# Where the first batch's bulk loads stand in SyncE's queue, in a fused decoder layer

### Which function is being tuned?

```python
x = x + attn(layernorm(x), Wq, Wkv, Wo, bo)     # 16 heads, ALiBi, window mask, weighted queries
x = x + xattn(layernorm(x), ctx, ctx)           # 32 query heads, 8 key/value heads of 16
x = x + ffn(layernorm(x), gate_w, ..., w1, w2, w3, shared_gate, shared_up, shared_down)
# ffn: top 4 of 32 experts for each token, plus a shared expert
```

### What was edited?

The bulk loads (output weights, gate weights, residuals of batches 1 to 5, the slot table, the shared expert's weights) are issued behind the first batch's two shift rows, where they were issued behind its query rows. Batch 1's residual goes second among them and has a semaphore of its own. The two high query parts are sent on `q_hi`, and the low one on `q_split`. In body 0 VectorE, not GpSimd, makes the low query part and the third part of the cross keys. At the end of body 0 TensorE transposes the next batch's rows ahead of this batch's second normalised rows.

```diff
 def later_loads():
-    for dst, src in ((wo_s, wo), (gw_s[:], gw)):
-        go(dst, src.rearrange("(c p) n -> p c n", p=P), "w_in")
-    for b in range(1, RING):
+    go(wo_s, wo.rearrange("(c p) n -> p c n", p=P), "w_in")
+    go(tokens(1), rows[:, 2:4], "x1_in")
+    go(gw_s[:], gw.rearrange("(c p) n -> p c n", p=P), "w_in")
+    for b in range(2, RING):
         go(tokens(b), rows[:, 2 * b:2 * b + 2], "x_in")
     go(slot_table, c_slots, "init_out")
     sp.wait_ge(s["const_moved"], 1)
     for dst, src in ((sg_s, sg), (su_s, su), (sd_s, sd)):
         go(dst, src.rearrange("(c p) n -> p c n", p=P), "shared_in")
...
-    hold(sp, s["q_split"], k + 1)
-    for m, part in enumerate((qh, qh, ql)):
+    for m, part, signal in ((0, qh, "q_hi"), (1, qh, "q_hi"), (2, ql, "q_split")):
+        hold(sp, s[signal], k + 1)
         go(qs[m:SPLIT_ROWS:3].bitcast(F32), part.bitcast(F32), "qs_in")
-    if k == 0:
-        later_loads()
...
     go(qs[100:101].bitcast(F32), nmh[:].bitcast(F32), "shift_in")
     go(qs[101:102].bitcast(F32), nml[:].bitcast(F32), "shift_in")
+    if k == 0:
+        later_loads()
...
 # GpSimd
-if a:
+if a and x:
     pool.wait_ge(s["q_hi"], k + 1)
     nc.gpsimd.tensor_tensor(ql, qf, qh.bitcast(F32), ALU.subtract).then_inc(s["q_split"], 1)
-    if a and v == AT_CONTEXT + 6:
+    if a and x and v == AT_CONTEXT + 6:
         pool.wait_ge(s["c_mid"], k + 1)
         nc.gpsimd.tensor_tensor(kp[2], kr, kp[1], ALU.subtract).then_inc(s["c_split"], 1)
...
 # VectorE, body 0
 queries()
+dve.wait_ge(s["q_hi"], k + 1)
+v_.tensor_tensor(ql, qf, qh.bitcast(F32), ALU.subtract).then_inc(s["q_split"], 1)
 context_rem()
+dve.wait_ge(s["c_mid"], k + 1)
+v_.tensor_tensor(kp[2], kr, kp[1], ALU.subtract).then_inc(s["c_split"], 1)
...
 if k == 0:
-    dve.wait_ge(s["x_in"], RING * 16)
+    dve.wait_ge(s["x1_in"], 16)
+if k == 1:
+    dve.wait_ge(s["x_in"], RING * 16 - 16)
...
 # TensorE, body 0
-    pe.wait_ge(s["xn2"], k + 1)
-    transpose_norm(xn2, pt, "n_t")
     pe.wait_ge(s["xn1"], k + 2)
+    pe.wait_ge(s["ln2_stats"], k + 1)
     transpose_norm(xn1, qa, "x_t")
+    pe.wait_ge(s["xn2"], k + 1)
+    transpose_norm(xn2, pt, "n_t")
```

More of the change, by code:

```diff
@@ L260, in build @@
         xo_bank = [va[:, :], va[:, :], pt[:, :]]
-        names = """mats_in const_in ident_ready const_moved const_ready clear x_in wkv_in wq_in w_in shared_in ctx_in
+        names = """mats_in const_in ident_ready const_moved const_ready clear x_in x1_in wkv_in wq_in w_in shared_in ctx_in
             ln1_stats ln2_stats ln3_stats ln1_rstd ln2_rstd ln3_rstd ln1_shift ln3_shift xn1 xn2 xn3 abs_sum diag x_t xt_ready cw_t
@@ L1559, in _ @@
                 elif a:
+                    pe.wait_ge(s["xn1"], k + 2)
+                    pe.wait_ge(s["ln2_stats"], k + 1)
+                    transpose_norm(xn1, qa, "x_t")
                     pe.wait_ge(s["xn2"], k + 1)
                     transpose_norm(xn2, pt, "n_t")
-                    pe.wait_ge(s["xn1"], k + 2)
-                    transpose_norm(xn1, qa, "x_t")
                 if g:
```

### What does the profiler show before the change?

The page is one execution under the profiler, slowest core; times in us unless marked ns, Lnnn a source line. Parts: engine busy times, 40 slices in busy tenths (PEclk is TensorE's granted clock), DMA queues, the critical chain, the costliest instruction groups (busy, mean ns, idle before and its releaser), DMA issues.

```text
span 1031.9 us, 16245 instructions
## 1 busy us (share of the span) xinstructions
PE 913.8 (89%) x6168; PEld 555.8 (54%) x6168; DVE 567.6 (55%) x1284; ACT 347.4 (34%) x699; POOL 328.7 (32%) x322
## 2 busy tenths in 40 slices
PE   5457899899999999999999999989999899998980
PEld 4335545654864764674674575364677444444440
DVE  1234855886785785796688677575352122222220
ACT  4031046246336325416425524516300122222210
POOL 4001000220530351242152053033314155555774
PEclk9568679999999999999999999989999999999995
DMA  4812301400410510340240230081433599999652
GB/s 140 292 41 71 73 3 48 118 3 26 126 36 2 133 35 2 83 125 3 79 106 24 67 99 2 20 289 42 133 113 93 170 327 328 336 332 308 137 65 32
DMA packets 101920, 115.14 MB, mean 112 GB/s; under 512 B 12482, under 2 KB 80352, under 8 KB 101840
## 3 DMA queue, kind: packets, MB, share of 16 engines
q1 hardware_dynamic: 83908, 94.42, 29.7%
q0 software_dynamic: 14480, 16.55, 8.2%
q10 hardware_dynamic: 3456, 3.15, 1.2%
HBM read 70.90 MB, written 16.88 MB: 85 GB/s over the span
## 4 chain that ended last, share of the span: by engine, by line
PE 55%; DMA 16%; DVE 12%; issue 6%; ACT 5%; SPq 2%; POOL 2%; ACTq 0%; POOLq 0%; DVEq 0%
DMA out<-arena,half_ids 8%; PE qa L1483 6%; PE qx L1421 5%; PE vb L1432 5%; DVE mxx L1028 4%; DMA out<-res,half_ids 4%; PE qa L1279 4%; PE pt L1197 4%; ACT arena L637 4%; PE qa L1197 3%; PE qx L1365 3%; PE qa L1615 3%; DMA qs<-arena 2%; SPq L365 2%; PE qa L1313 2%
## 5 line engine op out<-in xcount | busy, mean ns | idle before, releaser
L1028 DVE TENSOR_REDUCE mxx<-qx 128x2 f32<-128x512 f32 x256 | 168.2, 686 | 43.5 <-PE qx L1365 40.2
L637 ACT ACTIVATE arena<-qx 128x512 f32<-128x512 f32 x256 | 146.2, 601 | 128.6 <-PE qx L1421 107.8
L637 ACT ACTIVATE arena<-qa 128x512 f32<-128x512 f32 (+2 forms) x125 | 67.4, 540 | 214.8 <-PE qa L1615 100.2
L491 POOL TENSOR_TENSOR rstd<-mv,power 128x2 f32<-128x2 f32 x24 | 17.2, 718 | 376.3 <-DVE mv L864 376.3
L1615 PE MATMUL qa<-arena 128*128 128x512 f32 x256 | 116.9, 600 | 1.1 <-ACT arena L637 1.1
L1365 PE MATMUL qx<-arena 96*128 96x256 bf16 x512 | 102.9, 290 | 14.1 <-DVE mxx L1028 9.7
L1421 PE MATMUL qx<-arena 98*128 98x512 bf16 x256 | 94.8, 392 | 6.9 <-ACT arena L637 2.9
L624 POOL DMA_INDIRECT out<-arena,half_ids x44 | 68.6, 1559 | 59.9 <-DMA out<-arena,half_ids 26.9
L1432 PE MATMUL vb<-arena 128*32 128x256 f32 x1024 | 82.5, 394 | 1.6 <-ACT arena L637 0.4
L1365 PEld LDWEIGHTS qx<-arena 96*128 96x128 bf16 x512 | 46.3, 101 | 57.5 <-DVE mxx L1028 26.3
L1155 DVE SCALAR_TENSOR_TENSOR arena<-arena,qa 128x256 f32<-128x256 f32 x32 | 13.5, 422 | 111.6 <-ACT arena L637 108.3
(11 more groups left out here) (201 smaller groups left out, 1580.2 us busy)
## 6 DMA issues: line engine op xcount, KB each, us to landing
arena<-in_L_ffn_w SPq DMA_DIRECT2D x96, 512.0 KB
qs<-arena SPq DMA_DIRECT2D x24, 384.0 KB
arena<-arena SPq DMA_DIRECT2D x72, 128.0 KB, 3.3
res<-in_x SPq DMA_DIRECT2D x8, 512.0 KB, 8.2
xnd<-arena SPq DMA_DIRECT2D x8, 512.0 KB
ks<-arena SPq DMA_DIRECT2D x48, 64.0 KB, 2.0
arena<-arena SPq DMA_DIRECT2D x48, 64.0 KB
arena<-arena ACTq DMA_DIRECT2D x24, 128.0 KB, 3.5
```

The source lines that it names most:

```text
L637: nc.scalar.activation(dst, src, func, **kw).then_inc(s[signal], 1)
L1028: v_.reduce_max(mxx[:, col:col + 3:2], xbank[v % 2].rearrange("p (h n) -> p h n", h=2), AX.X).then_inc(s["x_max"], 1)
```

### What were the times without the change?

| | before |
|---|---|
| median of 3 runs | 1028.26 us (1026.06 to 1032.23) |
| profiled execution | 1033.69 us, its span 1031.9 us |
| TensorE busy | 913.8 us (89% of the span) |
| VectorE busy | 567.6 us (55%) |
| ScalarE busy | 347.4 us (34%) |
| GpSimd busy | 328.7 us (32%) |

### What was predicted before the run?

The prediction took body 0's unoverlapped waits on SyncE's in-order queue as the bound: 5.1 us from the shift row plus 1.4 from the splits, almost nothing from transposes, gives 6.5 us, to 1021.8 us (range 1016 to 1027).

### What happened to the run time?

Run time went down by 1.0%.

| | before | after |
|---|---|---|
| median of 6 runs each | 1027.18 us (1024.74 to 1032.23) | 1017.29 us (1015.58 to 1020.14) |
| ratio, 95% interval | | 0.9896 (0.9875 to 0.9918) |
| profiled execution | 1033.69 us, span 1031.9 us | 1020.14 us, span 1018.3 us |

The medians differ by 9.9 us; by the ratio the gain is 10.7 us (1027.18 times 0.0104), and by its interval 8.4 to 12.8 us (0.0082 and 0.0125). The two spans differ by more, 13.6 us: the profiled execution of before was longer than any of its timed runs, and holds stops that the profiles of the other kernels don't have (they are shown at the end). The profiled execution of after is the longest of its six. So the amount is taken from the timed runs, and the place from body 0 of the traces.

What follows compares the result with a forecast made beforehand.

Steps and rivals of the forecast that it cites:

- the second shift row lands earlier: Body 0, SyncE's queue: with the bulk behind it, the row lands at 51.7 instead of 56.8 us, about 5.1 us gained.
- the splits: Body 0: low query part made on VectorE (0.97 us) instead of GpSimd (1.82), first two transfers not waiting; 1.4 us taken.
- the turned transposes: TensorE's next transposes put first: almost no gain, since its 5.95 us idle until VectorE has normalised the rows stays.
- body 0 keeps no other work to fill TensorE: First body: no earlier batch's cross-attention to overlap, so each wait there moves the kernel's end.
- what it gains is kept to the end: After body 0: later bodies follow as a chain, nothing starts by a fixed clock, so the 6.5 us reappears at the end.
- the two cases: Body 0 query parts: 0.9 us gained for the third transfer, up to 1.9 for the first two no longer waiting.
- batch 1's residual could come too late: VectorE after the first weighed head, wanted about 57.2 us: needing 15.5 us it lands at 64.5, costs 7.3; 1029 us.

Runs made afterwards that it cites:

- the filler: Kernel before plus 18 matrix products nobody reads (bf16, 128x512) in TensorE's wait for body 0's shift rows: 1027.96 us, ratio 1.0002 (0.9984 to 1.0019).

### Why the direction was right and the gain larger than forecast

The forecast was a gain of 6.5 us, to 1021.8 us (range 1016 to 1027): 5.1 us because the second shift row lands earlier, 1.4 us from the subtraction on VectorE and the earlier query parts ("the splits"), and almost nothing from the turned transposes. Measured were 1017.3 us, in the range, and a gain of 9.9 us between the medians, 10.7 us by the ratio.

The main cause is that two short transfers on the path of the first body were made earlier. The shift rows landed in 2.0 us instead of 6.0 and were issued 1.2 us sooner after their data was ready, because the bulk loads no longer stood before them; and the query parts went out 1.9 us sooner, because none of them waited for the subtraction on GpSimd. Measured one by one, the loads alone gave a ratio of 0.9938 (0.9918 to 0.9957) and the splits alone 0.9962 (0.9945 to 0.9980). Their product is 0.9900, and the whole change measured 0.9896 (0.9875 to 0.9918): 1017.3 us after 1027.2.

Point by point:

- That body 0 keeps no other work to fill TensorE, and that what it gains is kept to the end: right. From the first transposed score to the end of the bodies the time was 667.7 to 670.9 us in six kernels that entered it at 49.5 to 57.1 us. So it is kept to within some 3 us, and no closer than that.
- That the second shift row would land 5.1 us earlier with the bulk behind it: right. With the loads moved alone, the transposed scores came 26.47 us after the query product instead of 31.62, which is 5.15; the kernel was 6.4 us faster, with an interval of 4.4 to 8.4 that holds it. The Trainium skill, in "DMA: Bandwidth & Descriptors", section "Queues, rings and completion order", says that on each DMA engine descriptors are consumed in ring order. The trace agrees: the same 12 KB took 5.96 us behind the bulk and 2.00 without it.
- That the splits bring 1.4 us: the term of the sum that was mis-sized. Alone they measured 3.9 us (2.1 to 5.7). The forecast averaged the two cases, 0.9 us for the third transfer and 1.9 for the first two. In the trace all three go out 1.9 us earlier, because the low part (0.96 us on VectorE) is ready before SyncE comes to the third transfer. With the splits alone the transposed scores came 2.1 us earlier, so this much is shown in body 0, and it is the lower end of the interval. What the rest of the 3.9 us is stays open. The profiles have 1.70 us in the first expert, whose eight products took 3.67 us in all four kernels with the splits and 5.37 in those without them, at a granted clock of 1.00 and 0.57. Nothing in the change touches those products, so no sum over body 0 could hold this. But whether every timed run has it is not shown, and from there to the end the executions scatter by more (219.4 to 222.0 us with the splits, 221.6 to 226.5 without).
- That the transposes gain almost nothing: right. Alone they measured 0.9999 (0.9985 to 1.0012), and the change without them 0.9895, the ratio of the change.
- That batch 1's residual could come too late: it didn't, and VectorE began with it without a wait at 56.67 us. That was close: the forecast gave it 8 us to land, and it had 7.1, of which it needed 6.4 at least. With one semaphore for all five residuals VectorE stopped for 4.51 us and the kernel took 1022.6 us.

The sum as the profiles give it: the transposed scores come 31.62 us after VectorE's query product before and 24.59 after, which is 7.0 us in body 0 (5.15 from the loads, 1.9 from the splits); with the 1.7 us in the first expert, if they hold in every run, it is 8.7 in all. The interval of the change is 8.4 to 12.8 us. What lies between 8.7 and the 9.9 of the medians or the 10.7 of the ratio is within the scatter of the runs, and no place was found for it: the profiled execution of the change took 1020.1 us, the longest of six that begin at 1015.6.

A rival for the rest was TensorE's clock in body 0: in the changed kernel the output projection took 8.85 us instead of 10.04, because more of it ran at the higher clock. A test on the kernel before kept TensorE busy in its wait for the shift rows. The projection then took 7.13 us and body 0 ended 3.1 us earlier, but the next keys ran at the lower clock, and the time was 1.0002 (0.9984 to 1.0019) of before, which leaves room for 1.6 us. In the changed kernel the trace shows the same: counted from the query product, the second transposes of body 0 start 8.8 us sooner than before (56.11 us, against 64.94), 1.8 more than the scores, but the third body's shift data is ready only 6.8 us sooner (183.49, against 190.28), after a stretch at the end of body 1 at a granted clock of 0.69 and 0.80 where with the loads moved alone it was 0.90 and 0.93. So a better clock in body 0 was given back there, and doesn't explain the rest. Another rival, that the order of TensorE's instructions removed stops in bodies 3 to 7, fell as well: the stops show only in the one profile of before, and not in four others with the same order.

### What carries over to other kernels?

Here a 12 KB transfer took 5.96 us behind some 6.6 MB of loads in the same queue, and 2.00 us ahead of them. So issue bulk behind the last small transfer that the first stage waits for, and look for a row whose time to landing is three times its median. Then give the part of the bulk that is wanted first a semaphore of its own, or the wait moves from the small transfer to the bulk (here 4.5 us of VectorE). What was gained by shorter waits in the opening stage of this pipeline was there at the end; what TensorE's clock gave there was gone two bodies later. Forecast a chain of transfers by its first issue: here the part that was made earlier, 1.9 us, came through whole, and taking the mean of two cases made the term too small.

### What did the runs show of the hardware that was not expected?

- The granted clock can be different in the same eight products after the same work and the same wait of 1.15 us: 0.57 in one window of 4 us (mostly the lower level, 1.2 GHz) and 1.00 in the other (2.4 GHz), 1.70 us in all. It was the same in every profile of kernels with the splits and the other in those without, though the splits lie 770 us earlier.
- In body 0 the moment of the rise moved as well. The kernel with the loads moved alone and the whole change have the same wait of 4.15 us before the transposed scores, and the projection behind them took 10.12 us in the one and 8.85 in the other. The Trainium skill, in "TensorE: Matmul & The Clock Gate", section "Part 1: The HAM clock gate (the "warmup" mystery)", says that the number of slow products at the start varies from run to run. No run here shows that, with one profile of each kernel: the projection took 8.84 or 8.85 us in three kernels with the splits (all but the one whose VectorE stopped for the residuals) and 10.04 to 10.12 in three without them and without the filler. In these three TensorE had waited 8.4 to 8.5 us before its first scores, and 6.6 in the others. What decides it isn't shown.
- SyncE's issue of six transfers of the cross keys took 7.12 us with the bulk on the queue, before and with the splits alone, and 3.80 us without it (4.19 with the loads moved alone). So the bulk delays not only the landing of what follows but also the issue of it.
